# First group of a cross network: first pair's loads issued alone, the second pair's first products moved to GpSimd, one transpose moved

**Trace summary.** How to read it: one execution, slowest core, us unless ns; L and a number is a source line. 1 busy time by engine, 2 the same in 40 slices (tenths; PEclk the granted TensorE clock), 3 DMA queues, 4 the chain that set the end, 5 groups by cost and what they waited for, 6 DMA issues and landing times.

```text
span 1184.5 us, 14459 instructions
## 1 busy us (share of the span) xinstructions
PE 1111.5 (94%) x5392; PEld 407.8 (34%) x5392; DVE 1098.7 (93%) x378; ACT 773.0 (65%) x1279; POOL 938.0 (79%) x627
## 2 busy tenths in 40 slices
PE   0178999999999999999999999999999999999999
PEld 0023334343333334333333433333343333334334
DVE  0089999999999999999999999999999999999994
ACT  0036675775767587676857667685866758577682
POOL 7777887888888988888898888889878888865431
PEclk9989999999999999999999999999999999999999
DMA  3364626264552626455362646536164653616300
GB/s 98 113 236 152 203 61 212 87 208 146 169 186 86 203 77 202 147 180 175 98 214 65 197 141 190 165 110 217 51 191 146 190 164 106 206 63 207 122 1 1
DMA packets 67024, 171.34 MB, mean 145 GB/s; under 512 B 14380, under 2 KB 23484, under 8 KB 66956
## 3 DMA queue, kind: packets, MB, share of 16 engines
q1 hardware_dynamic: 49244, 161.74, 38.6%
q0 software_dynamic: 16384, 4.23, 5.8%
q10 hardware_dynamic: 1328, 4.47, 1.0%
HBM read 161.98 MB, written 8.40 MB: 144 GB/s over the span
## 4 chain that ended last, share of the span: by engine, by line
PE 76%; DVE 10%; ACT 4%; issue 4%; DMA 3%; POOL 2%; SPq 0%; ACTq 0%; DVEq 0%
PE acc L502 61%; DVE z L819 9%; PE acc L457 8%; POOL looked_up L350 2%; PE stage L569 2%; ACT xk L654 2%; PE stage L558 1%; DMA x_t<-x_scratch 1%; ACT xk L648 1%; PE acc L471 1%; PE stage L559 1%; PE stage L428 1%; DMA x_b<-x_scratch 1%; PE stage L578 1%; ACT xk_pool L662 1%
## 5 line engine op out<-in xcount | busy, mean ns | idle before, releaser
L819 DVE TENSOR_TENSOR z<-x_b,xk 128x4096 f32<-128x4096 f32 (+1 forms) x320 | 1036.4, 3300 | 13.0 <-ACT xk L648 11.1
L502 PE MATMUL acc<-z,w_cin 128*64 128x512 f32 x3790 | 897.6, 594 | 13.3 <-DVE z L819 11.3
L350 POOL DMA_INDIRECT looked_up<-tbl,idx x512 | 487.6, 952 | 148.7 <-issue 141.3
L502 PEld LDWEIGHTS acc<-z,w_cin 128*64 128x64 f32 x3790 | 291.3, 137 | 585.6 <-issue 552.9
L654 ACT ACTIVATE xk<-acc 32x512 f32<-32x512 f32 x512 | 288.8, 564 | 7.7
L366 POOL TENSOR_TENSOR zp<-x_b,rep 128x2048 f32<-128x2048 f32 x60 | 272.9, 4571 | 16.6 <-issue 9.5
L648 ACT ACTIVATE xk<-acc 64x512 f32<-64x512 f32 x256 | 145.9, 570 | 184.2 <-DVE z L819 84.6
L380 POOL TENSOR_TENSOR zp<-x_b,xk_pool 128x2048 f32<-128x2048 f32 (+1 forms) x48 | 177.0, 3688 | 57.3 <-ACT xk_pool L662 22.9
L686 ACT ACTIVATE zs<-acc 64x512 f32<-64x512 f32 x128 | 135.3, 1057 | 6.5 <-ACT y_s L724 4.5
L502 PE MATMUL acc<-zp,w_cin 128*64 128x512 f32 x306 | 139.2, 592 | 0.0
L662 ACT ACTIVATE xk_pool<-acc 32x512 f32<-32x512 f32 x192 | 113.2, 590 | 2.9
(11 more groups left out here) (56 smaller groups left out, 226.8 us busy)
## 6 DMA issues: line engine op xcount, KB each, us to landing
x_b<-x_scratch SPq DMA_DIRECT2D x248, 512.0 KB, 7.4
rep<-x_scratch SPq DMA_DIRECT2D x31, 512.0 KB, 4.4
looked_up<-tbl,idx POOLq DMA_INDIRECT x512, 2.8
x_scratch<-x_t SPq DMA_DIRECT2D x31, 256.0 KB
x_b<-x_scratch ACTq DMA_DIRECT2D x8, 512.0 KB, 15.6
x_t<-x_scratch SPq DMA_DIRECT2D x15, 256.0 KB
w_cin<-w SPq DMA_DIRECT2D x2, 512.0 KB, 4.4
wt_s<-wt SPq DMA_DIRECT2D x1, 512.0 KB, 5.9
```

The costliest lines, as they stand in the source:

```text
L350: pool.indirect_dma_start(out=looked_up[0:SIZES[g], g % 2, m * D:(m + 1) * D], out_offset=None, in_=tables[m], in_offset=bass.IndirectOffs ...
L502: last = nc.tensor.matmul(to[H * c:H * (c + 1)], w_cin[:, layer - 1, k], rows_of((s, j, c), u), start=(k == 0), stop=(k == KT - 1))
L819: nc.vector.tensor_tensor(pair_at((s, j))[:, 0:last, first * n:after * n].rearrange("p t (c n) -> p t c n", n=n), x0_b[:, at, 0:last, firs ...
```

**Starting point.**

| what | value |
|---|---|
| median of 3 runs | 1185.35 us (1185.03 to 1185.62) |
| profiled execution: own time, span | 1186.29 us, 1184.5 us |
| TensorE busy in the span | 1111.5 us, 94% |
| VectorE busy | 1098.7 us, 93% |
| GpSimd busy | 938.0 us, 79% |
| ScalarE busy | 773.0 us, 65% |
| TensorE busy in 80-110, 110-140, 140-170 us | 27.35, 26.97, 28.32 of 30 us |
| TensorE busy in 170-200, 200-300, 300-500 us | 30.00 of 30, 99.73 of 100, 200.00 of 200 us |
| VectorE busy in 80-200 us | all of it |
| One lookup of GpSimd (L350) | 0.95 us, after 0.30 us of idle; one starts each 1.25 us |
| First pair's first and last load of a row set: product starts | 54.80 us, 61.43 us (L832) |
| All first loads (48.80 us on) are off the DMA engines | at about 77 us |

**Computes.**

```python
e = jnp.stack([tbl_f[ids[:, f]] for f in range(32)], axis=1)      # 2048 x 32 x 16
x0 = xk = e
for W in (W0, W1, W2):                                            # each ends in 64 rows
    xk = relu(einsum('bmd,bhd,mhk->bkd', x0, xk, W))
    outs.append(sum(xk, axis=2))
h = concatenate([concatenate(outs, axis=1), dense_ctx], axis=1)
h = maximum(h @ W_top1 + b_top1, 0)
h = maximum(h @ W_top2 + b_top2, 0)
y = h @ W_top3
```

**Modification.** In group 0 SyncE and ScalarE, which issue the loads, wait after the first pair's four row sets for one of them each to land before they issue the rest. The second pair's first layer is made by GpSimd, in two blocks, after 18 of the 32 lookups of group 1, and no longer by VectorE. The very first products, (s, j) = (0, 0), are cut in two by chunk, and each waits for its own chunk of `xk`. `transposes(1)` stands ahead of part j = 2 of step 1 instead of ahead of the step.

```diff
@@ dve_parts
-            return [(0,), (1,)] if j == 2 and s in POOL_STEPS else [(0, 1)]
+            return [(0,), (1,)] if (s, j) == (0, 0) or j == 2 and s in POOL_STEPS else [(0, 1)]
@@ counts
-                if s == 0 and j % 2 == 0:
-                    dve_made[0, j // 2, "l0"] = len(dve_made) + 1
+                if (s, j) == (0, 0):
+                    dve_made[0, 0, "l0"] = len(dve_made) + 1
...
+        for c in range(2):
+            pool_made[0, 1, "l0", c] = len(pool_made) + 1
@@ sync, first_front (ScalarE's first_loads gets the same wait on first_loaded[0][0])
                     for t in (1, 3):
                         sp.dma_start(*row_copy(0, p, 0, t)).then_inc(first_loaded[p][t], DMA)
+                    if p == 0:
+                        sp.wait_ge(first_loaded[0][1], DMA)
@@ gpsimd, layer0
                 pool.wait_ge(rep_loaded[p], DMA * (g + 1))
-                pool.wait_ge(x0b_loaded[at], T * DMA * loads)
+                if g == 0:
+                    for t in range(T):
+                        pool.wait_ge(first_loaded[p][t], DMA)
+                else:
+                    pool.wait_ge(x0b_loaded[at], T * DMA * loads)
...
-                        of_chunk(rep, g, c).unsqueeze(1).to_broadcast([P, T, cols(g)]), ALU.mult,
+                        of_chunk(rep_copy(g, p)[0], g, c).unsqueeze(1).to_broadcast([P, T, cols(g)]), ALU.mult,
@@ gpsimd, start
             look_up(0, range(M))
-            look_up(1, range(M))
+            look_up(1, range(0, 18))
+            layer0(0, 1)
+            look_up(1, range(18, M))
+            pool.wait_ge(zp_ready, pool_made[0, 1, "l0", 1])
@@ tensor, layer0
-                if g > 0:
+                if g + p > 0:
                     blocks_ready((g, p, "l0", 0), (g, p, "l0", 1))
                 for t in range(T):
-                    if g == 0:
+                    if g + p == 0:
                         pe.wait_ge(z_ready, z_counts[g, p, "l0", t])
@@ tensor, contract
                     if (s, j) == (0, 2):
                         layer0(0, 1)
+                    if (s, j) == (1, 2):
+                        transposes(1)
@@ tensor, iteration
-                if g + 1 < G:
+                if 0 < g < G - 1:
                     transposes(g + 1)
@@ vector, products
-                if i == 0:
-                    dve.wait_ge(xk_ready, 4 * s + 2 * arr + 2)
                 room((s, j))
                 for chunks in dve_parts(s, j):
                     first, after = chunks[0], chunks[-1] + 1
+                    if i == 0:
+                        dve.wait_ge(xk_ready, 4 * s + 2 * arr + after)
@@ vector, start (first_layer0 now makes pair 0 alone)
+            first_layer0()
             for j in range(4):
-                if j % 2 == 0:
-                    first_layer0(j // 2)
                 products(0, j)
```

More of the change, by code:

```diff
@@ L165, in build @@
             for j in range(4):
-                if s == 0 and j % 2 == 0:
-                    dve_made[0, j // 2, "l0"] = len(dve_made) + 1
+                if (s, j) == (0, 0):
+                    dve_made[0, 0, "l0"] = len(dve_made) + 1
                     for t in range(T):
                         z_count += 1
-                        z_counts[0, j // 2, "l0", t] = z_count
+                        z_counts[0, 0, "l0", t] = z_count
                 dve_made[s, j] = len(dve_made) + 1
@@ L763, in first_loads @@
                         act.dma_start(*row_copy(0, p, 0, t)).then_inc(first_loaded[p][t], DMA)
+                    if p == 0:
+                        act.wait_ge(first_loaded[0][0], DMA)
                 for p in range(PAIRS):
@@ L824, in products, with first_layer0 @@
                     ).then_inc(z_ready, 1)
[L826 to L829, removed]
+            def first_layer0():
+                at, loads = half_of(0, 0, 0)
+                dve.wait_ge(rep_loaded[0], DMA)
                 for t in range(T):
-                    dve.wait_ge(first_loaded[p][t], DMA)
+                    dve.wait_ge(first_loaded[0][t], DMA)
                     nc.vector.tensor_tensor(
-                        pair_at((0, p, "l0"))[:, t, 0:2 * cols(0)], x0_b[:, at, t, 0:2 * cols(0)],
-                        rep_copy(0, p)[0], ALU.mult,
+                        pair_at((0, 0, "l0"))[:, t, 0:2 * cols(0)], x0_b[:, at, t, 0:2 * cols(0)],
+                        rep_copy(0, 0)[0], ALU.mult,
                     ).then_inc(z_ready, 1)
```

**Effect.** Run time stayed within half a per cent, up by 0.30%.

| what | before | after |
|---|---|---|
| median time | 1185.30 us (16 runs) | 1188.49 us (16 runs, 1187.78 to 1189.63) |
| ratio | | 1.0030, 95% interval 1.0023 to 1.0036 |
| profiled execution, span | 1184.5 us | 1187.5 us |
| VectorE busy | 1098.7 us | 1095.3 us |
| GpSimd busy | 938.0 us | 946.6 us |

A forecast was written before the change was run, and what follows sets the result against it. TensorE, busy from 170 us, sets the end by how early it passes groups 0 and 1, paced until then by VectorE. Terms: -7.7 at step 1, +7.7 by group 1, net about 0: 1185.5 us, range 1183.0 to 1188.5.

The forecast's parts named there:

- The transposes were taken as free: Group 1's moved transposes on TensorE: only a little waiting for late lookups, inside the wait for block (1, 3); no cost.
- another wait: TensorE's wait for GpSimd's block (1, 3), forecast ready near 108.7 us where TensorE wants it near 99.5 us.
- The first pair's last load was to land about 5 us sooner: First pair's 2.6 MB alone on the DMA engines: ScalarE's first tiles start near 60 us instead of 65.46.
- The second pair's loads were to cost GpSimd under 1 us: GpSimd waits under 1 us for these loads; its later blocks come about 6.9 us later than before.
- the way to slower that the prediction named: Second pair's loads land 3 us after the 18th lookup, moving every later GpSimd block by that: 1188.2 us.
- Step 1 was to begin 7.7 us sooner: TensorE begins step 1 about 7.7 us sooner, from earlier first tiles and less VectorE work.
- The two gains that the prediction names: Early on: last row set about 5 us sooner (tiles near 60, not 65.46 us); VectorE loses 4.62 us of second-pair products.
- GpSimd's lag takes the gain back: GpSimd's blocks about 6.9 us later: group 1's first layer ready at 128.2 us, against use at 127.68; returns +7.7 by group 1.
- The 1.68 us gap before step 5 was to close: Gap before 166.01 us closes because VectorE is earlier, returning the same amount as TensorE's 1.6 us lateness at block (4, 3).

**Why the prediction was wrong.**

The prediction was no change, 1185.5 us with 62% for a time within 0.2%; measured were 1188.49 us, slower by 0.30%. The main cause is that two parts of the change each delay TensorE's first layer of group 1, from 127.68 us to 132.59 us with both, and TensorE makes good only 1.2 us of these 4.9 us before it is busy without a break, from 170 us on. Put into the kernel before alone, the moved transposes made it slower by 0.38% (1188.48 us; 0.33% by the medians); the second pair's first layer on GpSimd, with the cut first products, made it slower by 0.14% (1186.31 us); the waits between the loads with the cut first products alone changed nothing that could be measured (ratio 0.9999, 0.9990 to 1.0008). The losses don't add, as both paths end at that one first layer: with GpSimd's part taken back, and the transposes still moved, the kernel took 1188.71 us. Step by step:

- **The transposes were taken as free.** The prediction named only a small wait for late lookups, inside another wait. This is the step that failed worst. TensorE's place for them was not the point; what hangs on them is: a copy by ScalarE, a store, a load of `x_t`, ScalarE's square, and only behind it in ScalarE's order the tiles of step 3 and the copy that frees the bank of group 1's first layer. In the trace before this copy ended at 127.58 us, 0.1 us before TensorE started that layer, and the only slack on the way was a wait of 3.23 us of ScalarE for VectorE behind the square; the prediction took the layer's start as TensorE's own and did not ask what filled the gap of 1.09 us ahead of it ("issue"). With the move alone the transposes came 8.3 us later (102.16 for 93.87), the square 8.2 us, and the first layer 4.9 us later, which is 8.2 less the 3.23 us of slack. In the whole change the transposes came 6.1 us later, and in that trace the path frees the bank at 130.4 us, 2.8 us later than before.
- **The first pair's last load was to land about 5 us sooner; ScalarE's first tiles came 1.0 us sooner.** What holding back the other loads frees was mis-sized. From 49.0 to 58.5 us the DMA engines moved 254 GB/s after and 257 before, against 386 and 378 from 58.5 to 77 us; 2.6 MB at 254 GB/s take 10 us, so that the first pair alone fills this stretch. Without the waits, but with all else of the change, the stretch had 268 GB/s and the first tiles started as early (64.10 against 64.45 us), so the waits gave nothing here. Where the 1.0 us comes from stays open.
- **The second pair's loads were to cost GpSimd under 1 us; they cost 5.07 us.** SyncE sent its part of them only at 58.56 us, and the row set that GpSimd waited for landed at 71.7. So GpSimd's lag was 10.5 us and not 6.9. This was the way to slower that the prediction named, with 3 us of waiting and 1188.2 us, and the measured time looks like it. That is in part luck: taking the load waits away shortened GpSimd's wait to 3.20 us and gave 1187.06 us, some 0.8 us less by the ratios, and taking all of GpSimd's part away gave nothing, as the late transposes alone hold the time there.
- **Step 1 was to begin 7.7 us sooner; it began 2.85 us sooner.** The two gains that the prediction names, 5.5 us at the first tiles and 4.62 us of VectorE's work, do not add up to 7.7 us, and no term between them is given. In the trace after the tiles gave 1.0 us, and VectorE's gain was partly lost: GpSimd ended the second pair's first layer at 80.9 us, only 0.5 us before VectorE had (81.4 us), when TensorE was already waiting for it (0.56 us), and VectorE then stood idle 2.61 us for the tiles behind it.
- **That GpSimd's lag takes the gain back was right in its mechanism.** TensorE stood 8.56 us at GpSimd's block of step 1. The clock behind it was left out: granted at 0.50 after the wait, it made the block take 5.9 us, 2.4 us more. But the wait and the clock at that place were not the cause by themselves: with that block moved ahead of eight lookups both vanished there, came back at group 1's first layer (6.44 us), and the kernel took 1189.73 us.
- **The 1.68 us gap before step 5 was to close because VectorE would be earlier; it closed because TensorE was later.** ScalarE's copies that the gap waited for started at 164.98 us in the trace after, 1.3 us later than before (163.69); TensorE came there 5.4 us later (its transposes at 169.01 for 163.58) and went on at once, at 169.69 us. So the step came out by luck. With the moved transposes alone, where VectorE saves nothing, it closed in the same way: 6.6 us of delay at these transposes became 4.9 us at step 5.
- **The time of 1188.49 us lies at the very end of the forecast's range (1188.5 us).** The range held a slower kernel for GpSimd's wait alone, so this is no merit of the reasoning.

What stays open: in the trace of the whole change three things reach group 1's first layer within 2.3 us of each other (ScalarE's copy at 130.4, GpSimd's block at 131.8, TensorE itself at 132.6), and differences of 0.1% between the variants lie inside their intervals. No run puts the transposes back with all else of the change kept. The version with the load waits and the cut alone gained nothing measurable; VectorE's saving of 3.4 us comes only with GpSimd's part, and no version shows it as time.

**What to carry to other kernels.**

Before a small instruction is moved, follow what hangs on it through the other engines' orders, and add up the slack on the way: here four transposes, 0.75 us together, fed a copy, a store, a load and a square that stand ahead of a bank's release 34 us later, with 3.23 us of slack between them. A short gap named "issue" in front of a contraction is worth a look at every wait in the code there, as one of them may be the real limit. When two late paths meet at one instruction, undo each alone and put each in alone: here undoing one (GpSimd's part) showed nothing, while putting in one (the moved transposes) showed a loss as large as the whole.

**What the runs showed of the hardware.**

- Holding other loads back did not raise the rate at which the first ones came: 254 GB/s with the others held back, 257 in the kernel before and 268 with the change but without the waits, in the same 9.5 us. The Trainium skill, page "DMA: Bandwidth & Descriptors", section "Issuing engines are not separate DMA queues", says that DMAs of different issuing engines run interleaved on the same 16 engines; these runs neither contradict it nor tell where the lower rate at the start comes from.
- TensorE's granted clock stood at 0.50 of full speed, the 1.2 GHz level, from 113.0 to 117.3 us after 8.56 us without matmuls; one after the other, the matmuls of a kind then started each 0.86 us instead of 0.43, and 2.4 us were lost. In four other runs, after idle times of 3.16, 4.68, 5.11 and 6.44 us, the next 16 matmuls took 5.35, 5.35, 5.56 and 5.89 us, against 3.65 otherwise; after 1.59 us they took 3.65. After 6.91 us in the run with GpSimd's part alone the clock was 0.50 from 97.3 to 101.0 us: the transposes took 1.13 us (0.75 otherwise) and the three blocks behind them 11.81 us, against 10.5 for three blocks otherwise. The Trainium skill, page "TensorE: Matmul & The Clock Gate", section "Part 1: The HAM clock gate", has the same two levels, 1.2 GHz for an array that was idle and 2.4 GHz for a busy one; by that the traces agree.
- The load of `x_t` is the last of six that SyncE issues in a row. It took about 12 us from issue to use in the kernel after (108.22 to 120.60) against 10.5 us before (104.14 to 114.62). The next four loads were issued 4.7 us behind it in the kernel after (112.90) and 9.9 us behind it before (114.08). Two other runs agree: it took 11.5 us with the next loads 6.4 us behind (GpSimd's part alone), and 12.4 us with them 4.6 us behind (the moved transposes alone). That the later loads slow the earlier one is the likely reading; no run separates the two.
